# A two-layer graph network: adjacency load, cap, centring and output statistics at other places in the turn

### What does this kernel compute?

```python
# layer 0: attention with 4 heads of 32 features
adj     = where(all(adj == 0, axis=-1), 1e-6, adj)
support = x @ weight                                  # [512, 4, 32]
w       = leaky_relu(f1[None, :] + f2[:, None], 0.2)  # [head, 512, 512], f1 and f2 from support
masked  = w @ adj                                     # [head, 512, 512]
attn    = softmax(where(masked != 0, masked, -inf))
out     = tanh(attn @ support + bias + x @ proj_w.T + proj_b)
x1      = layernorm(x + out)
# layer 1: dense attention
v, q, k = (relu(x1 @ W.T + b) for W, b in the three projections)
h       = clip((q @ k.T) * adj, 0, 9e13) - 9e15 * (1 - adj)
result  = layernorm(x1 + softmax(h) @ v)
```

### Which lines change?

SyncE issues the load of the next but one adjacency behind the first two f2 loads, where it stood behind head 0's move and the fourth f2 load. GpSimd makes cap directly behind head 1's split, where it stood behind head 2's split and the statistics of x1. VectorE centres x1 in slot 11 (12 before) and takes the output statistics in slot 5 (6 before). In the turn behind the last graph's scores, TensorE makes 40 transposes of the identity, which nothing reads, ahead of the x1t job.

```diff
-CENTRE = 12
+CENTRE = 11
-LATE_STATS2, END_LATE_STATS2 = 6, 3
+LATE_STATS2, END_LATE_STATS2 = 5, 3
+SPARE = 40
@@ SyncE
                     load_f2(t, 0)
                     load_f2(t, 1)
+                if g + 2 < GRAPHS:
+                    sp.wait_ge(s_cap, g + 1)
+                    sp.nop(nofuse=True)
+                    load_adj(g + 2)
...
                     move_head_0(t)
                 if t.next:
                     load_f2(t, 3)
-                if g + 2 < GRAPHS:
-                    sp.wait_ge(s_cap, g + 1)
-                    sp.nop(nofuse=True)
-                    load_adj(g + 2)
                 if t.moved:
                     move_pair(t)
@@ TensorE
+            def spare_transposes(t):
+
+                into, place = bank(t, "x1t"), t.place["x1t"]
+                pe.wait_ge(s_read[place], t.read_no["x1t"])
+                for _ in range(SPARE):
+                    nc.tensor.transpose(into[:, 0:P], ident[:], ident[:])
...
+                    if t.job.get(s) == "x1t" and not t.heads:
+                        spare_transposes(t)
                     if s in t.job:
                         side_job(t, t.job[s])
@@ VectorE
-                    if s == CENTRE + (t.later + 1 if g == SECOND else 0) and t.prev:
+                    if s == CENTRE and t.prev:
@@ GpSimd
                 if t.heads:
                     split(t, 1)
+                    if g == 0:
+                        for b in range(NB):
+                            pool.wait_ge(s_adj_first[b], 16)
+                    else:
+                        pool.wait_ge(s_adj[t.p], loads(g, t.p))
+                    if t.dense:
+                        pool.wait_ge(s_masked, t.tile(DENSE + NB - 1) + 1)
+                    pool.nop(nofuse=True)
+                    nc.gpsimd.tensor_scalar(cap[t.p][:], adj_sb[t.p][:], 2 * NEG_PENALTY, -NEG_PENALTY, ALU.mult,
+                                            ALU.add).then_inc(s_cap, 1)
                 if t.late_out:
                     inverse_std(mean_var2, ...)
                 if t.heads:
                     split(t, 2)
                 if t.prev:
                     inverse_std(mean_var, ...)
                 if t.own_out:
                     inverse_std(mean_var2, ...)
                 if t.heads:
-                    (the same waits and the same cap)
                     split(t, 3)
```

More of the change, by code:

```diff
@@ L1125, in _ @@
                     split(t, 1)
-                if t.late_out:
-                    inverse_std(mean_var2, var_eps2, rstd2, s_stats2, s_eps2, s_rstd2, g - 2, centre2)
-                if t.heads:
-                    split(t, 2)
-                if t.prev:
-                    inverse_std(mean_var, var_eps, rstd, s_stats, s_eps, s_rstd, g)
-                if t.own_out:
-                    inverse_std(mean_var2, var_eps2, rstd2, s_stats2, s_eps2, s_rstd2, g - 1, centre2)
-                if t.heads:
                     if g == 0:
@@ L1147, in _ @@
                                             ALU.add).then_inc(s_cap, 1)
+                if t.late_out:
+                    inverse_std(mean_var2, var_eps2, rstd2, s_stats2, s_eps2, s_rstd2, g - 2, centre2)
+                if t.heads:
+                    split(t, 2)
+                if t.prev:
+                    inverse_std(mean_var, var_eps, rstd, s_stats, s_eps, s_rstd, g)
+                if t.own_out:
+                    inverse_std(mean_var2, var_eps2, rstd2, s_stats2, s_eps2, s_rstd2, g - 1, centre2)
+                if t.heads:
                     split(t, 3)
```

### What does the profiler show before the change?

One profiled execution on the slowest core, in us unless ns is written; L12 is line 12 of the kernel. 1 busy time (PEld: TensorE's weight loads), 2 busy tenths in 40 slices (PEclk: granted clock), 3 DMA queues, 4 the chain that ended last, 5 costly groups with the idle time before them and its releaser, 6 DMA issues. The chain is left out here.

```text
span 885.4 us, 13919 instructions
## 1 busy us (share of the span) xinstructions
PE 813.4 (92%) x3904; PEld 569.8 (64%) x3904; DVE 691.0 (78%) x1678; ACT 618.7 (70%) x1342; POOL 571.9 (65%) x450
## 2 busy tenths in 40 slices
PE   5999999799898999979997999969999799999975
PEld 3876667476575767647675676736767476776743
DVE  4668879599696989949897698858989598897654
ACT  5786676578676687847878578666777569687644
POOL 3886578386674959639595576937677396768120
PEclk9999899899999999989999899989999899999988
DMA  4233724736446474554647364474734746452000
GB/s 148 60 73 76 173 69 109 194 92 169 105 129 161 108 181 111 139 127 129 166 113 191 74 171 117 107 196 85 188 92 125 181 104 177 109 145 60 13 12 25
DMA packets 95597, 106.39 MB, mean 120 GB/s; under 512 B 13472, under 2 KB 63776, under 8 KB 95520
## 3 DMA queue, kind: packets, MB, share of 16 engines
q1 hardware_dynamic: 95088, 104.91, 47.5%
q10 hardware_dynamic: 432, 0.59, 0.2%
HBM read 41.55 MB, written 5.18 MB: 53 GB/s over the span
## 5 line engine op out<-in xcount | busy, mean ns | idle before, releaser
L527 PE MATMUL score<-adj_r,w_hi 128*128 128x512 f32 x1024 | 313.5, 428 | 0.1
L723 ACT ACTIVATE neg_h<-neg_h,neg_max 128x512 f32<-128x512 f32 x256 | 184.5, 721 | 177.3 <-DVE neg_max L854 176.9
L1088 POOL TENSOR_TENSOR w_lo<-w,w_hi 128x1024 fp32r<-128x1024 f32 x126 | 300.9, 2388 | 10.3
L527 PE MATMUL score<-adj_r,w_lo 128*128 128x512 f32 x1024 | 276.9, 392 | 0.8 <-DVE w_lo L905 0.8
L527 PEld LDWEIGHTS score<-adj_r,w_hi 128*128 128x128 f32 x1024 | 184.8, 190 | 68.0 <-issue 35.9
L527 PEld LDWEIGHTS score<-adj_r,w_lo 128*128 128x128 f32 x1024 | 192.7, 188 | 44.5 <-DVE w_lo L905 1.7
L845 DVE TENSOR_SCALAR zero_pen<-score 128x512 bf16<-128x512 f32 x256 | 175.0, 683 | 52.4 <-PE score L527 52.3
L1081 POOL CAST w_hi<-w 128x1024 fp32r<-128x1024 f32 x126 | 131.3, 1042 | 115.6 <-ACT w L759 92.1
L759 ACT ACTIVATE w<-f_all,f,row_scale 128x512 f32<-128x512 f32 x252 | 200.9, 805 | 0.0
L854 DVE CUSTOM_DVE_ANT_0 neg_h<-score,zero_pen 128x512 f32<-128x512 f32 x256 | 169.2, 661 | 7.9 <-DVE zero_pen L845 0.2
L1103 POOL TENSOR_SCALAR var_eps<-mean_var 128x4 f32<-128x4 f32 x32 | 7.6, 239 | 163.6 <-DVE mean_var L930 162.6
(11 more groups left out here) (116 smaller groups left out, 981.6 us busy)
## 6 DMA issues: line engine op xcount, KB each, us to landing
pairT<-turned SPq DMA_DIRECT2D x224, 128.0 KB, 5.7
adj_sb<-in_adj SPq DMA_DIRECT2D x15, 1024.0 KB, 13.6
f_all<-f_rows_dram SPq DMA_DIRECT2D x60, 256.0 KB, 9.5
probT<-probT SPq DMA_DIRECT2D x224, 64.0 KB, 3.0
probT<-turned_dense SPq DMA_DIRECT2D x224, 64.0 KB, 2.0
xT_sb<-in_xT SPq DMA_DIRECT2D x16, 256.0 KB, 10.2
x_sb<-in_x SPq DMA_DIRECT2D x16, 256.0 KB, 5.5
out<-out_sb SPq DMA_DIRECT2D x16, 256.0 KB, 4.8
```

The costliest lines, as they stand in the source:

```text
L527: mm = nc.tensor.matmul(score[s % RING][:], part[:, b, i * P:(i + 1) * P], adj_r[t.p][:, b, :], start=(part is w_hi[k] and b == 0), stop=( ...
L723: op = nc.scalar.activation(prob[s % RING][:], neg_h[s % RING][:], ACT.Exp, scale=-1.0, bias=neg_max[t.p][:, i, h:h + 1], accum_out=sums[t ...
L1088: nc.gpsimd.tensor_tensor(w_lo[h % 2][:, part, :], w[h % 2][:, part, :], w_hi[h % 2][:, part, :].bitcast(F32), ALU.subtract).then_inc(s_lo, 1)
```

### How fast was the old version?

| what | before |
|---|---|
| median of 3 runs | 890.37 us (883.77 to 891.72) |
| profiled execution: time, span | 887.17 us, 885.4 us |
| mean granted TensorE clock | 0.969 |
| busy: TensorE, VectorE, ScalarE, GpSimd | 92%, 78%, 70%, 65% |
| TensorE waits for x1 before the x1t transposes | 6.4 us in 12 turns, longest 3.5; 5.0 us in the last turn |
| pair move behind the adjacency load of 411.70 us | starts at 417.97 us, its 16 issues last 10.19 us |
| pair move, adjacency load: median from issue to landing | 5.7 us for one of 16 issues; 13.6 us |
| GpSimd idle ahead of the output statistics at 439.14 us | 4.44 us |
| transfers while the pair moves of 417 to 432 and 472 to 487 us run | mostly 240 to 265 GB/s |

### What did the forecast say?

The prediction took TensorE, busy 92%, as the bound. From 890 us, 50 us for pair waits and their clock (58 if all go), 3 for centring and 2 for transposes gave about 835; it predicted 834 us, 820 to 860 8 times in 10.

### What happened to the run time?

Faster: a run takes 1.5% less time than it did.

The changed kernel takes 872.72 us (median of 4 runs, 869.14 to 878.14), the kernel before beside it 887.76 us: a ratio of 0.9845, 95% interval 0.9802 to 0.9888. It is faster by 1.6%, some 15 us and not 50.

A forecast was written before the change was run, and what follows sets the result against it.

The forecast's parts named there:

- not 50: Whole kernel: gain counted for the pair waits and their clock, 50 us out of 58 us if every pair wait goes.
- It stands directly ahead of the pair move, and the transfers queue: SyncE's transfers: the adjacency load issued directly ahead of the pair move delays it; value products idle 37.4 us in 8 turns.
- The price of 4 us for its 1 MB: Transfer queue: 1 MB of adjacency in front of the pair move costs some 4 us at 240 to 260 GB/s.
- the prediction's bad turn: Turn with adjacency load issued at 465.11, pair move at 466.50; the move's issues last 13.48 us in place of 10.19.
- What decides is the adjacency load; every pair wait goes, with little delay from the loads behind: Value products: the adjacency load decides whether a turn waits; moving it removes 37 us, perhaps leaving a microsecond or two in some turns.
- SyncE fills its queue: SyncE: head 0's and pair moves start 4 us later, all 14 turns wait 6 us; near 945 us; slower by over 1%: 0.03.
- Each wait costs 2.7 us of clock, 21 us in all: Value products after a pair wait: 32 matmuls take 6.2 us in place of 3.6; 8 x 2.7 = 21 us.
- Centring earlier takes 3 us: VectorE's earlier centring of x1 removes perhaps 3 of the 6.4 us that TensorE waits for x1.
- The spare transposes save 2 us: Last turn: 40 transposes fill 4.4 of the 5.0 us wait; projections and scores behind run at full clock, 2 us saved.

### Why was the prediction wrong: the load was not alone ahead of the pair move?

The direction and the lever were right; the size was not: 834 us forecast, 820 to 860 given, 872.7 us measured.

1. **"It stands directly ahead of the pair move, and the transfers queue": right.** TensorE's value products waited 37.4 us for the pair move. With the early load and the early cap alone the kernel took 870.0 us beside 886.1, as fast as with the whole change. The price of 4 us for its 1 MB fits too, as far as two single turns can tell: from the first issue of the pair move to the value products that waited for it went 20.2 us in the prediction's bad turn and 15.9 us in the turn at 559 us after the change.

2. **"What decides is the adjacency load; every pair wait goes, with little delay from the loads behind": wrong, and this is the step that failed.** 22.4 of the 37.4 us stayed. The main cause is f2's fourth load, 256 KB read from device memory, to which I gave no price. It had stood 0.6 us ahead of the adjacency load all along and now stood directly ahead of the pair move. In the turn looked at, it is issued at 558.47 and the pair move from 559.11. Until 565.1 the transfers run at 52 and 49 GB/s, and nearly all packets are that load's own rows of 512 B; only then do they run at 260, so the 2 MB land 3.3 us too late. Priced by its bytes at that full rate the load would be 1 us; at the 44 GB/s measured it is about 6 us (an estimate), more than the 1 MB of the adjacency. The same six slow microseconds lay behind the adjacency load of 411.70 before the change, and there too the packets were f2's. All turns of the changed kernel say the same: in the six in which the pair move was issued 0.6 to 0.9 us behind that load TensorE waited 2.7 to 3.5 us, in the other eight, 1.7 us or more behind it, at most 1.5. With that load issued ahead of head 0's move, and nothing else changed, the stretch runs at 169 and 208 GB/s from the start, the waits fall to 7.0 us and the kernel takes 853.6 us, 19 less than the changed one. The Trainium skill, page "DMA: Bandwidth & Descriptors", section "Queues, rings and completion order", says that SyncE's transfers use one ring on each DMA engine and that descriptors are consumed in ring order. The trace agrees: from 559.6 to 565.0 us, with ten issues of the pair move made, 441 of 444 packets were still of f2's size. Why these packets move so slowly, while an output store in rows of the same 512 B ran at 203 GB/s, no run here shows.

3. **The early load made f2's fourth load late.** SyncE issues in program order. Behind the early load f2's third load blocked SyncE 3 to 5.5 us in most turns, 54.5 us in all; before the change it never took over 0.6 us, 6.6 us in all, and with the adjacency load alone put back 7.1 us. (xT blocked up to 4.5 us, but up to 4.3 before too.) So the last issue of head 0's move ended at 558.4, the fourth f2 load came behind it at 558.47 and the pair move 0.6 us later, before that load had moved. With the early load cut to a quarter of its bytes the waits were 12.4 us and the time 848.4 us, although f2's third load still blocked about 4 us. The prediction named this way ("SyncE fills its queue": the pair move 4 us late in every turn, near 945 us) and set it aside as a far case; it happened in a milder form: the pair move started mostly 12.6 to 13.9 us ahead of the need where it had been 14.7, about 0.9 us of that by VectorE (step 5). The terms of that case give 890 + 122 - 58 - 5 = 949 us.

4. **"Each wait costs 2.7 us of clock, 21 us in all": too high.** I took the excess of one turn for all eight, and one of the eight is a wait of 0.25 us. The value products took 13.5 us more than at the full clock, summed over the eight: a wait of 5.43 us cost 2.65, one of 2.95 us nothing. After the change the excess is 9.4 us, so clock returned 4 us. Shorter waits did not end it: after 3.31 us the granted clock averaged 0.55 and the products took 6.43 us in place of 3.57, while after 3.43 us in another turn they took 3.58.

5. **"Centring earlier takes 3 us": the waits for x1 went, all 6.4 us of them, and a new one ate the gain.** In slot 11 the centring delays row_zero until GpSimd's w_lo subtraction has begun. It then lasts until that ends (445.08 and 445.06 us), 2.15 us as the median of 16 in place of 0.9; VectorE's busy time rose by 16 us. VectorE ran 0.9 us late, and sp0 waited 0.6 us in 12 turns, 7.3 us. With the centring alone back in slot 12 row_zero took 0.94 us, those waits were 0.8 us, and the kernel took 866.6 us, though with 5.7 us of waits for x1 again; the interval overlaps that of the changed kernel. The Trainium skill, page "SBUF — State Buffer", section "Who interferes with whom", states that VectorE and GpSimd share a pair of SBUF ports, and that in VectorE's two-port modes whoever issues first holds it for a whole instruction. The trace agrees, with two ends 0.02 us apart; in which mode row_zero ran, it does not show.

6. **"The spare transposes save 2 us": they saved 1.3 us and it was given back.** They last 4.53 us and fill the wait for x1, which falls from 5.04 to 0.67 us, and the projections behind them run at the full clock. The four dense scores still take 3.67 us. Later matmuls that had run at the full clock ran at the lower level (1.91 us for a group that took 1.06 before); why the clock fell there stays open. The last turn is 40.9 us long; it was 40.5.

The sum of the profile then closes: 15.0 us of pair waits, 4.1 of clock and 6.4 of waits for x1 gone, 7.3 of new waits: 18.2 us, beside spans of 885.4 and 867.4 us. That is a sum of the largest terms; smaller ones, as the last turn's 0.4 us, are left out.

### What carries over to other kernels?

When a load moves away from a transfer that someone waits for, look at what then stands directly ahead of that transfer, and look at the rows that were left out of your own excerpt: the costly transfer may have stood there all along. In a queue that is served in order, price each transfer by the rate at which it moves in the trace and not by its bytes: 256 KB cost about 6 us here, 1 MB about 4. Price a move on the issuing engine too: here one more load in flight made an issue behind it take 4 us in place of 0.5. Before a small VectorE operation is shifted by a slot, see which GpSimd instruction it will then meet.

### What did the runs show of the hardware that was not expected?

- A 128 x 4 VectorE operation on SBUF took 0.16 us free and up to 2.15 us beside a GpSimd subtraction of 2.40 us, and ended with it.
- A 256 KB load from memory, the same row read for every partition in rows of 512 B, moved at about 44 GB/s and held back a 2 MB move inside SBUF behind it for 6 us; without it the move ran at 169 to 208 GB/s at once. An output store in rows of 512 B ran at 203 GB/s.
- Behind two f2 loads and an adjacency load SyncE's next f2 issue took 46.4 us over 14 turns with 256 KB of adjacency and 54.5 us with 1 MB; without the adjacency load there 7.1 us.
- The same wait of 3.3 to 3.4 us cost 2.9 us of clock in one turn and nothing in another; what decides it stays open.
